# Projection work at the front of each pipeline step, projection norm in its middle, and all steps written out

### Which function is being tuned?

```python
x = layernorm(x_in)
for i in range(2):
    h = layernorm(x, ln1_g[i], ln1_b[i])
    q, k, v = heads(h @ wq[i] + bq[i]), heads(h @ wk[i] + bk[i]), heads(h @ wv[i] + bv[i])
    att = softmax(where(allowed, q @ k.T * scale, -inf))
    x = x + (att @ v) @ wo[i] + bo[i]
    h2 = layernorm(x, ln2_g[i], ln2_b[i])
    x = x + gelu(h2 @ w1[i] + b1[i]) @ w2[i] + b2[i]
x = x_in + layernorm(layernorm(x, lnf_g, lnf_b))
x = x + layernorm(routed_experts(layernorm(x)))   # router, 32 experts, gather back
```

### What was edited?

- The transpose of the normed input moves from head 2 to head 0 of a step, with its copy `hT` (now two buffers). The q and k projections and their evacuation move from head 4 to head 2.
- VectorE's second part moves from head 7 to head 5. GpSimd makes `rest` and `parts` ahead of the router norm and the final norm.
- SyncE issues the group 0 reads of the stack directly behind the writes of the parts, ahead of the maximum rows of the next item.
- The norm ahead of the projection moves from the end of a step to its middle (head 7, or 11 in a step that takes a new sequence), except where its input is only made in that step (`pre_waits`). The second statistics of the final norm move from head 8 to head 12.
- The loop is gone: all steps are written out, and the `hold` operations go with it.

```diff
         self.router = oldest if oldest is not None and oldest.l == 1 else None
+        self.pre_waits = self.pre is not None and self.last is not None and self.pre.l == 1 and self.pre.b == self.last.b
+
+
+def first_layer(b):
+
+    return max(b, 2 * b - AHEAD + 1)
...
-    hT = sb("hT", [P, T])
+    hT = [sb(f"hT{p}", [P, T]) for p in range(2)]
...
-        for s in range(first, 2 * FIRST_LOOP):
-            step(Step(s), None)
-        with eng.Fori(FIRST_LOOP, LAST_LOOP + 1) as i:
-            for c in range(2):
-                step(Step(i=i, c=c), (i, c))
-        for s in range(2 * LAST_LOOP + 2, 2 * NB + 4):
-            step(Step(s), None)
+        for s in range(first, 2 * NB + 4):
+            step(Step(s))
...
-            if (g == 1 or isinstance(item.o, int)) and due(16 * item.o - 32 + 8 * g + 8):
+            if due(16 * item.o - 32 + 8 * g + 8):
...
             if w.proj is not None:
                 c = w.proj
-                if isinstance(c.o, int):
-                    if due(96 * (c.o - 1)):
-                        sp.wait_ge(sem("stack_in1"), 96 * (c.o - 1))
+                if due(96 * (c.o - 1)):
+                    sp.wait_ge(sem("stack_in1"), 96 * (c.o - 1))
                 sp.wait_ge(sem("parts"), c.o + 1)
                 k_rows = k_d[c.p].rearrange("a d h t -> (d h) a t")
                 sp.dma_start(q_d[c.p].rearrange("a d h t -> (d h) a t"), parts[:, :, 0:T]).then_inc(sem("parts_out"), 16)
                 sp.dma_start(k_rows[:, :, 0:T], parts[:, :, T:2 * T]).then_inc(sem("parts_out"), 16)
                 sp.dma_start(k_rows[:, :, T:KW], parts[:, :, T:T + P]).then_inc(sem("parts_out"), 16)
+                read_stack(c, 0)
             if w.next is not None:
                 max_rows(w.next, 0)
-            if w.proj is not None:
-                read_stack(w.proj, 0)
-
...
-            hold(pool, o)
...
-        def step(w, _):
-            if w.router is not None:
...
+        def project_in(item):
+            if due(item.o):
+                pool.wait_ge(sem("hn_mm"), item.o)
+            normalize("proj", item.o, 2 * item.o + 2, hn[:, :, :], tiles(x_of(XR, item.b)), "hn")
+
+        def step(w):
             if w.proj is not None:
                 o = w.proj.o
                 pool.wait_ge(sem("qk32"), o + 1)
@@ -690,20 +659,28 @@
             if w.proj is not None:
                 pool.wait_ge(sem("part1"), w.proj.o + 1)
                 pool.tensor_tensor(parts[:, 2, :], rest[:, :], parts[:, 1, :], ALU.subtract).then_inc(sem("parts"), 1)
+            if w.router is not None:
+                f = w.router.b
+                normalize("f3", f, 2 * f + 2, tiles(x_of(XR, f)), tiles(x_of(XO, f)), "xt")
+            if w.final is not None:
+                f = w.final.b
+                normalize("f1", f, 2 * f + 2, fin[:, :, :], tiles(x_of(XR, f)), "f1_norm")
+                pool.wait_ge(sem("f1_norm"), f + 1)
+                pool.tensor_tensor(fin[:, :, :], fin[:, :, :], lnf[:, 0:1, :].to_broadcast([P, 2, P]), ALU.mult).then_inc(sem("f1_g"), 1)
+                pool.wait_ge(sem("f1_g"), f + 1)
+                pool.tensor_tensor(fin[:, :, :], fin[:, :, :], lnf[:, 1:2, :].to_broadcast([P, 2, P]), ALU.add).then_inc(sem("f1_b"), 1)
+            if w.pre is not None and not w.pre_waits:
...
+            if w.pre is not None and not w.pre_waits:
+                if w.raw is not None:
+                    r = w.raw.b
+                    normalize("raw", r, 2 * r + 2, tiles(x_of(XR, r)), tiles(x_of(XO, r)), "x_inner")
+                project_in(w.pre)
             if w.final is not None:
                 f = w.final.b
                 normalize("f2", f, 2 * f + 2, fin[:, :, :], fin[:, :, :], "f2_norm")
                 pool.wait_ge(sem("f2_norm"), f + 1)
-                hold(pool, f)
                 pool.tensor_tensor(tiles(x_of(XO, f)), tiles(x_of(XO, f)), fin[:, :, :], ALU.add).then_inc(sem("x_attn"), 1)
-            if w.raw is not None:
...
+            if w.pre is not None and w.pre_waits:
+                project_in(w.pre)
...
-            hold(dve, b)
...
-            hold(dve, o)
...
-        def step(w, _):
+        def project_stats(item):
+            if item.l == 0:
+                dve.wait_ge(sem("x_inner"), item.b + 1)
+            else:
+                dve.wait_ge(sem("ffn_out"), first_layer(item.b) + 1)
+            if due(item.o):
+                dve.wait_ge(sem("sub_proj"), item.o)
+            stats("proj", XR, item.b)
+            aggregate("proj", item.o)
...
-                if j == 7 and w.proj is not None:
+                if j == 5 and w.proj is not None:
                     dve.wait_ge(sem("rest"), w.proj.o + 1)
                     dve.tensor_copy(parts[:, 1, :], rest[:, :]).then_inc(sem("part1"), 1)
+                if j == (11 if w.raw is not None else 7) and w.pre is not None and not w.pre_waits:
+                    project_stats(w.pre)
                 if j == 8 and w.next is not None:
                     minus_max(w.next, 0)
-                if j == 8 and w.final is not None:
+                if j == 10 and w.next is not None:
+                    minus_max_rows(w.next, 0)
+                if j == 12 and w.final is not None:
                     f = w.final.b
                     dve.wait_ge(sem("f1_b"), f + 1)
                     if due(f):
                         dve.wait_ge(sem("sub_f2"), f)
                     stats("f2", fin, None)
                     aggregate("f2", f)
-                if j == 10 and w.next is not None:
-                    minus_max_rows(w.next, 0)
...
-            if w.pre is not None:
-                if w.pre.l == 0:
-                    dve.wait_ge(sem("x_inner"), w.pre.b + 1)
-                elif w.last is not None:
-                    dve.wait_ge(sem("ffn_out"), w.last.o + 1)
-                if due(w.pre.o):
-                    dve.wait_ge(sem("sub_proj"), w.pre.o)
-                stats("proj", XR, w.pre.b)
-                aggregate("proj", w.pre.o)
+            if w.pre is not None and w.pre_waits:
+                project_stats(w.pre)
...
-                if j == 2 and w.proj is not None:
+                if j == 0 and w.proj is not None:
                     c = w.proj
                     act.wait_ge(sem("hn_mm"), c.o + 1)
-                    if due(c.o):
-                        act.wait_ge(sem("v_mm"), c.o)
-                    act.activation(hT[:, :], mb_ps[:, 0:T], ACT.Identity, scale=cols[:, 0, c.l:c.l + 1],
+                    if due(c.o - 1):
+                        act.wait_ge(sem("v_mm"), c.o - 1)
+                    act.activation(hT[c.p][:, :], mb_ps[:, 0:T], ACT.Identity, scale=cols[:, 0, c.l:c.l + 1],
                                    bias=cols[:, 1, c.l:c.l + 1]).then_inc(sem("hT"), 1)
-                if j == 4 and w.proj is not None:
...
+                if j == 0 and w.proj is not None:
+                    c = w.proj
+                    if due(c.o):
+                        pe.wait_ge(sem("qk32"), c.o)
+                    pe.wait_ge(sem("hn"), c.o + 1)
+                    for t in range(2):
+                        last = pe.transpose(mb_ps[:, t * P:(t + 1) * P], hn[:, t, :], ident[:, :])
+                    last.then_inc(sem("hn_mm"), 1)
...
-                        last = pe.matmul(ma_ps[:, t * P:(t + 1) * P], hT[:, t * P:(t + 1) * P], wv[c.l][:, :],
+                        last = pe.matmul(ma_ps[:, t * P:(t + 1) * P], hT[c.p][:, t * P:(t + 1) * P], wv[c.l][:, :],
...
                 if j == 2 and w.proj is not None:
                     c = w.proj
-                    if due(c.o):
-                        pe.wait_ge(sem("qk32"), c.o)
-                    pe.wait_ge(sem("hn"), c.o + 1)
-                    for t in range(2):
-                        last = pe.transpose(mb_ps[:, t * P:(t + 1) * P], hn[:, t, :], ident[:, :])
-                    last.then_inc(sem("hn_mm"), 1)
+                    pe.wait_ge(sem("hT"), c.o + 1)
+                    for side, wt in enumerate((wq, wk)):
+                        last = pe.matmul(mb_ps[:, side * T:(side + 1) * T], wt[c.l][:, :], hT[c.p][:, :], start=True, stop=True)
+                    last.then_inc(sem("qk_mm"), 1)
...
-                if j == 4 and w.proj is not None:
-                    c = w.proj
-                    pe.wait_ge(sem("hT"), c.o + 1)
-                    for side, wt in enumerate((wq, wk)):
-                        last = pe.matmul(mb_ps[:, side * T:(side + 1) * T], wt[c.l][:, :], hT[:, :], start=True, stop=True)
-                    last.then_inc(sem("qk_mm"), 1)
```

More of the change, by code:

```diff
@@ L48 @@
 DUMP = E * CAP
-FIRST_LOOP, LAST_LOOP = 4, 11
 KW = T + P
@@ L98, with __init__ @@
 class Step:
[L101 to L107, removed]
+    def __init__(self, s):
+        at = lambda d: item_at(s + d)
         self.pre = at(3)
@@ L141, in due @@
     def due(value):
[L144 to L157, removed]
+        return value > 0
     q_d = [nc.dram_tensor(f"q_parts_d{p}", (3, HD, H, T), BF16, kind="Internal").ap() for p in range(2)]
```

(49 more changed lines are left out.)

### What does the profiler show before the change?

One profiled execution on the slowest core, in us unless ns is written; L12 is line 12 of the kernel. 1 busy time (PEld: TensorE's weight loads), 2 busy tenths in 40 slices (PEclk: granted clock), 3 DMA queues, 4 the chain that ended last, 5 costly groups with the idle time before them and its releaser, 6 DMA issues.

```text
span 1078.9 us, 21170 instructions
## 1 busy us (share of the span) xinstructions
PE 757.7 (70%) x6571; PEld 519.6 (48%) x6572; DVE 640.1 (59%) x1896; ACT 582.3 (54%) x1147; POOL 494.2 (46%) x837
## 2 busy tenths in 40 slices
PE   0136797777888988888898888887788964208900
PEld 0113465555565655555555555565555544207800
DVE  0345675565677867767677778676676523703435
ACT  0414475566676766666666677676666732003314
POOL 2222323232465655546465556536363567560064
PEclk9987898999999989999889899899888977557955
DMA  4153244454222223222222222232222000016224
GB/s 100 42 125 73 63 142 119 116 134 100 66 57 57 56 57 73 58 68 65 59 63 58 56 56 74 57 71 68 55 68 60 3 1 0 33 55 123 61 57 102
DMA packets 82684, 74.17 MB, mean 69 GB/s; under 512 B 26048, under 2 KB 70080, under 8 KB 82624
## 3 DMA queue, kind: packets, MB, share of 16 engines
q1 hardware_dynamic: 80576, 69.23, 25.4%
q0 software_dynamic: 2048, 4.20, 1.5%
HBM read 47.38 MB, written 25.23 MB: 67 GB/s over the span
## 4 chain that ended last, share of the span: by engine, by line
PE 41%; DMA 21%; SPq 15%; POOL 8%; issue 6%; DVE 5%; ACT 4%; DVEq 0%; POOLq 0%; ACTq 0%
DMA k_stack<-k_parts_d 15%; PE pv_ps L1004 9%; PE sm_ps L982 7%; SPq L590 7%; PE st_ps L992 3%; POOL xbuf_d L306 3%; SPq L592 3%; PE ma_ps L1113 3%; POOL probs L311 3%; PE sm_ps L538 3%; PE st_ps L990 3%; PE mb_ps L1090 2%; DMA q_stack<-nm_rows 2%; PE ma_ps L1060 2%; PE mb_ps L1113 2%
## 5 line engine op out<-in xcount | busy, mean ns | idle before, releaser
L794 DVE TENSOR_REDUCE maxes<-sm_ps 128x2 f32<-128x512 f32 x512 | 339.3, 682 | 162.6 <-PE sm_ps L982 159.1
L892 ACT ACTIVATE probs<-st_ps 128x512 f32<-128x512 f32 x512 | 292.1, 605 | 182.8 <-PE st_ps L992 177.9
L982 PE MATMUL sm_ps<-k_stack,q_stack 113*128 113x256 bf16 x1024 | 208.0, 291 | 127.6 <-DMA k_stack<-k_parts_d 99.7
L982 PEld LDWEIGHTS sm_ps<-k_stack,q_stack 113*128 113x128 bf16 x1024 | 89.6, 102 | 176.4 <-DMA k_stack<-k_parts_d 70.1
L1004 PE MATMUL pv_ps<-probs,v_pad 128*32 128x256 f32 x2048 | 156.0, 428 | 0.2 <-ACT probs L892 0.2
L992 PE MATMUL st_ps<-q_stack,k_stack 116*128 116x256 bf16 x512 | 142.8, 282 | 0.0
L990 PE MATMUL st_ps<-q_stack,k_stack 116*128 116x128 bf16 x512 | 117.3, 229 | 19.5 <-DMA q_stack<-nm_rows 13.7
L991 PE MATMUL st_ps<-q_stack,k_stack 116*128 116x128 bf16 x512 | 115.0, 225 | 0.0
L685 POOL TENSOR_TENSOR rest<-qk,parts 128x512 f32<-128x512 f32 x32 | 37.0, 1156 | 144.4 <-ACT parts L929 144.4
L656 POOL TENSOR_TENSOR rs_proj<-mv_proj,eps_mh 128x2 f32<-128x2 f32 x32 | 6.2, 194 | 186.4 <-DVE mv_proj L730 186.4
L1004 PEld LDWEIGHTS pv_ps<-probs,v_pad 128*32 128x32 f32 x2048 | 57.5, 118 | 57.9 <-issue 38.5
(11 more groups left out here) (173 smaller groups left out, 1545.9 us busy)
## 6 DMA issues: line engine op xcount, KB each, us to landing
k_stack<-k_parts_d SPq DMA_DIRECT2D x64, 144.0 KB
q_parts_d<-parts SPq DMA_DIRECT2D x32, 192.0 KB, 2.1
k_parts_d<-parts SPq DMA_DIRECT2D x32, 192.0 KB, 2.4
q_stack<-q_parts_d SPq DMA_DIRECT2D x64, 96.0 KB
k_stack<-k_parts_d SPq DMA_DIRECT2D x64, 96.0 KB
q_stack<-q_parts_d SPq DMA_DIRECT2D x64, 64.0 KB
k_parts_d<-parts SPq DMA_DIRECT2D x32, 96.0 KB, 2.2
k_stack<-k_parts_d SPq DMA_DIRECT2D x64, 48.0 KB
```

Source lines behind the costliest of these rows:

```text
L794: dve.tensor_reduce(maxes[w.next.p][:, j, :], sm_ps[j % 2][:, :, :], AX.X, ALU.max).then_inc(sem("maxed"), 1)
L892: act.activation(probs[:, j % 8, :], st_ps[j % 2][:, :, :].rearrange("p a b -> p (a b)"), ACT.Exp, scale=SCALE).then_inc(sem("exp"), 1)
L982: last = pe.matmul(bank[:, a, :], qst[item.p][rows, h, a * P:(a + 1) * P], kst[item.p][rows, h, a * P:a * P + T], start=True, stop=True)
```

### How fast was the old version?

| what | value |
| --- | --- |
| time, median of 3 | 1074.45 us (1070.1 to 1083.56) |
| the profiled execution: its time, its span | 1081.51 us, 1078.9 us |
| granted TensorE clock, mean | 0.872 |
| TensorE busy | 757.7 us (70%) |
| VectorE, ScalarE, GpSimd busy | 640.1, 582.3, 494.2 us |
| DMA moved | 74.17 MB, mean 69 GB/s |

### What was expected?

The prediction took a loop through DMA, not one engine, to bound the attention steps. Savings of 1.5 + 0.2 + 0.3 = 2.0 us in some 26 full steps, 52 us, gave 1023 us, range 988 to 1056 us.

### What happened to the run time?

Change in run time: -6.3%.

The kernel took 1009.0 us (median of 4, 1007.04 to 1011.14) against 1077.18 us before (median of 4): a ratio of 0.937, 95% interval 0.930 to 0.944. It is faster by 6.3%, and the time lies in the stated range.

A forecast was written before the change was run, and what follows sets the result against it.

The forecast's parts named there:

- the loop binds: Attention steps: a loop through DMA, not one engine, binds; each microsecond off the chain shortens the step until another engine binds.
- about 2.0 us a step in 26 full steps, 52 us: Full attention steps: 1.5 + 0.2 + 0.3 = 2.0 us saved in some 26 steps, 52 us.
- 3.1 us in each of 32 steps: Row scores' idle time for the read of k_stack: 99.7 us, about 3.1 us in each of 32 steps.
- the parts 1.5 us: Split of q and k: parts should end about 1.5 us earlier, the second part no longer waiting for head 7.
- the clock: Start of a step: a shorter idle stretch should cost less granted clock, an estimated 0.3 us.
- the maximum rows out of the reads' way: SyncE's issues: taking the maximum rows out of the way of the stack reads gives perhaps 0.2 us.
- strongest way to the other side: VectorE waits for rest and the new norm, late maximum rows: 1 us net per step, about 1100 us; slower over 2% 0.06.
- The other half of that danger: Maximum rows land behind six reads and hold the first column scores; part of the case of about 1100 us.

### Why was the prediction right in its mechanism, and where its terms were off?

**Main cause.** The attention steps were bound by a closed loop: a step's first scores, projection, split into parts, write to DRAM, read back, next step's first scores. Over twenty full steps, from the ninth item's first row scores to the 29th's, the first read of the stack was issued 16.0 us after the step's first row scores before and 13.4 us after (medians), and the mean period of a step fell from 24.5 to 22.6 us. Over all 31 periods the mean fell from 24.8 to 22.4 us. That is 74 us, all of the difference between the two profiled spans (73.6 us); the medians of the kernel's times differ by 68 us. The idle time of the row scores for k_stack fell from 99.7 us to 20.2 us, which is the fill of the pipeline. The list of waits before (us in all, times, longest):

```profile
PE sm_ps L982 <- DMA k_stack<-k_parts_d: 99.7, 33, 17.2
```

That the loop binds is shown without touching any compute engine: with only SyncE's order put back, so that the reads stood behind the maximum rows, the kernel took 1058.7 us and the wait was 61.3 us again. In that run the granted clock of the 4 us behind the first row scores was 1.00 in all twenty full steps, so what it lost there was not a slower clock behind the gap.

**Two gates.** The read waits for the later of two things: the parts in DRAM, and, when the maximum rows go first in SyncE's program, the maximum rows, which VectorE has at its head 10. Taking away one gate leaves the other. In the full steps before, they opened almost together: the first read was issued 2.4 us behind the end of the last write's issue, against 1.8 us after (medians). With the projection early and the reads behind the maximum rows it was 4.3 us. From the written-out steps alone (ratio 0.991), the reads ahead with the projection's old heads gave 0.973, the earlier heads with the reads behind gave 0.981, and both together 0.937. Each alone is worth 1.0 to 1.8 points, both 5.4; in these runs the smaller moves of GpSimd and of the norm were in.

**Where the terms were off.** The prediction was that the loop binds and that about 2.0 us a step in 26 full steps, 52 us, would come back. The mechanism and the place held; the gain was 68 us, and the terms were mis-sized:

- It spread the wait evenly, 3.1 us in each of 32 steps. The longest wait, 17.2 us, was the fill of the pipeline and stayed; in the twenty full steps the first row scores waited 2.1 us in the mean.
- It gave the parts 1.5 us. They end 9.2 us after the first row scores in the median full step, not 12.1: 2.9 us. With the projection and VectorE's second part put back to their old heads it is 11.1 us. So the heads are worth 2.0 us, and the other 0.9 us is the pace of the old step, which the prediction had as a term of its own, the clock.
- It gave the granted clock 0.3 us a step. In the kernel before, the projection starts 5.9 us after the first row scores (median of the full steps), and the granted clock of the 4 us behind them is 0.67 in the mean. In the kernel after with the old heads put back it starts at 5.1 us, and the clock is 0.98: about 0.9 us a step. TensorE's busy time fell as well, from 757.7 to 726.2 us, but it is no price: with the norm back at the end of the step it was 713.1 us, and the kernel was no faster. The stretch view shows one step: 4 us ahead of and 4 us behind the first scores before, then 4 us from the first scores after (columns: stretch, its length, then busy us of TensorE, its weight loads, VectorE, ScalarE, GpSimd; granted clock; DMA share; GB/s):

```profile
510.00:514.00 4.00, 0.71 (x7) 0.48 (x6) 1.28 (x7) 1.24 (x3) 3.40 (x9) 0.79 0.38 109
514.00:518.00 4.00, 3.83 (x25) 1.97 (x26) 2.67 (x12) 1.03 (x2) 1.34 (x4) 0.50 0.12 43
```

```profile
490.50:494.50 4.00, 4.00 (x43) 2.92 (x42) 3.71 (x13) 3.31 (x8) 2.35 (x5) 1.00 0.37 98
```

Before, TensorE was busy 0.71 us of the 4 us ahead of the first scores, and the granted clock behind them was 0.50, the 1.2 GHz level. After, it is 1.00, the 2.4 GHz level. The weighting group of head 1 took 1.94 us at the low level and 1.07 at the high one, the v projection 1.22 and 0.71: 1.4 us in this step, all of it on the way to the projection. The Trainium skill, "TensorE: Matmul & The Clock Gate", Part 1, says that the throttled state is the default and activity releases it; the trace agrees in these two steps, 0.50 behind the idle stretch and 1.00 without it.

- It gave the maximum rows out of the reads' way 0.2 us a step. In the full steps before they held the read some 0.6 us (2.4 against 1.8), since the parts had landed in DRAM hardly earlier than the rows left. Once the parts are early the rows are the gate: with the reads behind them again the kernel took 50 us longer, 0.8 us in each of the twenty full steps and 3.8 us in each of the first eight.
- It counted only full steps. The first eight, from the first item's first row scores to the ninth's, gave 27 of the 74 us, 3.4 us each. In four of them, the fifth to the eighth, the first read was issued 4.6 to 8.2 us behind the last write before, and 1.8 to 3.0 us after. SyncE's queue also carries loads for the routed stage around these steps; that they delay the maximum rows is not shown.
- It added the terms up. Its 2.0 us agree with the 1.9 us of a full step by luck: the parts and the clock were too small in the sum, and a part of what the read gained (2.5 us) became slack, as the first scores no longer wait for the read.

**What the chain kept.** The write itself did not shrink. From issue to landing the q parts took 2.1 us before and after, and the two writes of the k parts 2.4 and 2.2 us before. After, the page's list of DMA issues has (count, KB each, us to landing):

```profile
q_parts_d<-parts SPq DMA_DIRECT2D x32, 192.0 KB, 2.1
k_parts_d<-parts SPq DMA_DIRECT2D x32, 192.0 KB, 2.6
...
k_parts_d<-parts SPq DMA_DIRECT2D x32, 96.0 KB, 2.7
```

**The other parts.** Writing the steps out, alone, gave 1070.5 us, 0.9%. Putting GpSimd's router and final norms ahead of rest and parts again gave 1026.9 us, 1.1 points of the ratio, with intervals that overlap a little: rest then stands behind the final norm and VectorE at head 5 waits for it, 24.2 us in all. That is the danger which the prediction named as its strongest way to the other side; after the whole change the wait is 7.0 us, the same as before, because the parts go first on GpSimd. The other half of that danger, maximum rows that land behind six reads, exists but is small: the column scores wait 13.2 us in all for DMA (7.7 us named as the maximum rows, 5.5 us as k_stack), against 14.3 us before. Moving the projection norm to the middle of the step was worth nothing measurable: at the end of the step 1007.9 us, with 6.3 us of waits for it in all.

### What carries over to other kernels?

Where an engine idles for a read at the start of every step, follow the chain back around the whole period, and count every issue that stands ahead of the read in its queue's program together with what that issue waits for. Two gates of which only the later one counts hide each other, so a trial of one alone can look like a small gain. Compare the pace of the stretch behind an idle gap with the same work elsewhere in the trace: a gap can cost its own length and a slower clock behind it. Read a gain stage by stage before it is multiplied by a count of steps: here it was 3.4 us in the early steps and 1.9 in the full ones.

### What did the runs show of the hardware that was not expected?

An idle stretch of 3.5 us at the row scores, in a stretch of 4 us with TensorE busy 0.71 us, was followed by 4 us at a granted clock of 0.50, which made a group of 16 matmuls 1.94 us instead of 1.07. So in this step the gap cost 1.4 us more in the chain, behind itself, than its own length. Of the twenty full steps before, 15 had a granted clock of 0.50 to 0.63 in the 4 us behind the first row scores and five had 1.00, though the row scores had waited 1.3 to 2.5 us ahead of those five as well. So the idle time at the row scores alone does not tell which steps run slow.
